# A graph kernel's spline passes: two of the 64 gathered tiles of a turn fetched row by row by SyncE and ScalarE

## The diff under test

In every spline pass, from the second turn on, GpSimd leaves out the last tile of the halves 1 and 3 of a turn. SyncE fetches that tile of half 1, ScalarE that of half 3: each brings the tile's 128 row numbers into one partition of SBUF (`row_places`), loads them 16 at a time into registers and issues 128 transfers of a single row of 128 bytes. ScalarE does 40, 40, 40 and 8 of its rows behind the four clears of a turn; SyncE does its 128 in a row. Each waits for its 128 rows and then raises a semaphore, for which VectorE waits before the last quarter of those halves.

```diff
--- before.py
+++ after.py
@@ -83,6 +83,8 @@
 BIG = 1.0e30
 TABLE_PARTS = ((0, 25), (25, 50), (50, 75), (75, NT))
 PARTS = len(TABLE_PARTS)
+FETCHERS = {1: "sp", 3: "act"}
+SHARES = (0, 40, 80, 120, 128)
 EPS = 1e-5
 assert ET * P >= E and NT % BT == 0 and BLOCKS % 2 == 0 and ET % P == 0 and HALVES * G == ET
 
@@ -167,6 +169,7 @@
         tilech = nodes[:, :].rearrange("p (c t) -> p c t", c=SCAL)
         all_src = nodes[:, (SCAL - 1) * ET:].bitcast(I32)
         all_attr = nodes[:, (SCAL - 4) * ET:(SCAL - 1) * ET]
+        row_places = {r: big[0:1, NP + WIN + P * n:NP + WIN + P * (n + 1)].bitcast(I32) for n, r in enumerate(FETCHERS)}
         xn = sb("xn", [P, NT, C])
         xc_flat = sb("xc", [P, NT * C])
         xc = xc_flat[:, :].rearrange("p (t c) -> p t c", c=C)
@@ -396,6 +399,10 @@
         gathered = {p: [sem(f"got_{p}{r}") for r in range(RING)] for p in TABLE if p not in SPLINE}
         quarter_in = [[sem(f"quarter_in{r}{s}") for s in range(SUBS)] for r in range(RING)]
         rows_in = [sem("rows_in0"), sem("rows_in1")]
+        places_held = sem("places_held")
+        places_in = {r: sem(f"places_in{r}") for r in FETCHERS}
+        row_in = {r: sem(f"row_in{r}") for r in FETCHERS}
+        rows_fetched = {r: sem(f"rows_fetched{r}") for r in FETCHERS}
         rows_out = [sem(f"rows_out{r}") for r in range(RING)]
         attr_in = [sem("attr_in0"), sem("attr_in1")]
         bas_ready = Signal(sem("bas_ready"), {}, lead=2, wide={"gin1": halves})
@@ -534,9 +541,51 @@
                 eng.sem_inc(asked_pool, 1)
 
 
-        def quarter_landed(eng, name, p, r, s, uses):
-
-            hold(eng, name, quarter_in[r][s], uses * (16 * SUB) + 16 * SUB * TURNS * SPLINE.index(p))
+        def by_rows(p, close, r, t):
+
+            return close and p in SPLINE and t == G - 1 and r in FETCHERS
+
+        def quarter_landed(eng, name, p, r, s, uses, close=False):
+
+            l = SPLINE.index(p)
+            if by_rows(p, close, r, s * SUB + SUB - 1):
+                hold(eng, name, quarter_in[r][s], uses * (16 * (SUB - 1)) + (16 + l * (16 * (SUB - 1) * TURNS + 16)))
+                hold(eng, name, rows_fetched[r], uses + l * (TURNS - 1))
+                return
+            hold(eng, name, quarter_in[r][s], uses * (16 * SUB) + 16 * SUB * TURNS * l)
+
+        class RowFetch:
+
+
+            def __init__(self, eng, r):
+                self.eng, self.r, self.loaded = eng, r, 0
+                self.regs = [eng.alloc_register(f"row{r}_{n}") for n in range(G)]
+
+            def places(self, p, turn):
+
+                eng, r, l = self.eng, self.r, SPLINE.index(p)
+                hold(eng, FETCHERS[r], u_ready.sem, u_ready.done(p, SUBS * (RING * turn + r - RING) + SUBS - 1))
+                e0 = turn * (RING * G * P) + (r * G + G - 1) * P
+                eng.dma_start(row_places[r], src_row.rearrange("p e -> (p e)")[bass.ds(e0, P)].unsqueeze(0))\
+                   .then_inc(places_in[r], 16)
+                hold(eng, FETCHERS[r], places_in[r], 16 * turn + 16 * (TURNS - 1) * l)
+                eng.sem_inc(places_held, 1)
+
+            def fetch(self, p, q0, q1):
+
+                eng, r = self.eng, self.r
+                for q in range(q0, q1):
+                    if q % G == 0:
+                        eng.load(self.regs, row_places[r][:, q:q + G])
+                    node = eng.snap(self.regs[q % G], min_val=0, max_val=N)
+                    eng.dma_start(rows(p, r)[q:q + 1, G - 1, :], TABLE[p][bass.ds(node, 1), :]).then_inc(row_in[r], 16)
+
+            def landed(self):
+
+                eng, r = self.eng, self.r
+                eng.wait_ge(row_in[r], 16 * P)
+                eng.sem_inc(row_in[r], -16 * P)
+                eng.sem_inc(rows_fetched[r], 1)
 
         def half_landed(eng, name, p, r, uses):
 
@@ -682,6 +731,9 @@
                         if j == 1 and q < len(STARTS) - 1:
                             load_segments(q + 1)
 
+            fetcher = RowFetch(sp, 1)
+            sp.sem_inc(rows_fetched[1], 1)
+
             def rest(close):
                 index_loads("gin1", close)
                 sp.wait_ge(counted, 1)
@@ -707,6 +759,12 @@
                                          (pen_b, dst_ext[2:2 + P * ET])):
                             sp.dma_start(dst.bitcast(I32), src.rearrange("(p e) -> p e", p=P)).then_inc(seg_in, 16)
                         sp.dma_start(pen_self.bitcast(I32), src_row).then_inc(seg_in, 16)
+                    if close and p in SPLINE:
+                        sp.wait_ge(stored, 16 * PARTS * (STORES.index(p) + 1))
+                        with sp.Fori(1, TURNS) as i:
+                            fetcher.places(p, i)
+                            fetcher.fetch(p, 0, P)
+                            fetcher.landed()
                     if not close or p == "gin2":
                         index_loads(p, close)
                     if p == "gin2" and close:
@@ -775,6 +833,8 @@
                     if not held:
                         hold(pool, "pool", idx_in[r], (use + 1) * 16 + 16 * ring_uses(p, close, r))
                     for t in range(G):
+                        if by_rows(p, close, r, t) and k >= RING:
+                            continue
                         tile = (DENSE[p] if near else 0) + k * G + t if held else 0
                         place = all_src[:, tile:tile + 1] if held else idx[:, r, t:t + 1]
                         pool.indirect_dma_start(
@@ -1300,12 +1360,24 @@
 
                 clear(1).then_inc(mom_zero.sem, 1)
                 clear(0).then_inc(mom_zero.sem, 1)
-                with act.Fori(0, HALVES // 2) as i:
-                    for h in range(2):
-
-                        k = 2 * i + h
-                        hold(act, "act", agg_ps.sem, agg_ps.done(p, k))
-                        clear(1 - h).then_inc(mom_zero.sem, 1)
+
+                def turn_(i, first=False, last=False):
+                    for r in range(RING):
+                        hold(act, "act", agg_ps.sem, agg_ps.done(p, RING * i + r))
+                        clear(1 - r % 2).then_inc(mom_zero.sem, 1)
+                        if r < RING - 1 and not first:
+                            fetcher.fetch(p, SHARES[r + 1], SHARES[r + 2])
+                            if r == RING - 2:
+                                fetcher.landed()
+                        if r == RING - 1 and not last:
+                            fetcher.places(p, i + 1)
+                            fetcher.fetch(p, SHARES[0], SHARES[1])
+
+                act.wait_ge(stored, 16 * PARTS * (STORES.index(p) + 1))
+                turn_(0, first=True)
+                with act.Fori(1, TURNS - 1) as i:
+                    turn_(i)
+                turn_(TURNS - 1, last=True)
 
             def collect():
 
@@ -1369,6 +1441,8 @@
                             dst = nodes[:, bass.ds(c * ET, ET)].rearrange("p (q r) -> p r q", r=RCH)
                         nc.scalar.activation(dst, src, ACT.Copy).then_inc(cturned.sem, 1)
 
+            fetcher = RowFetch(act, 3)
+            act.sem_inc(rows_fetched[3], 1)
             act.wait_ge(ones_set, 1)
             nc.scalar.activation(warm[:, :], work[:, C:C + 1], ACT.Copy)
             turn("x")
@@ -1623,7 +1697,7 @@
 
                 g, t0 = SUBS * k + s, s * SUB
                 if close:
-                    quarter_landed(dve, "dve", p, r, s, uses)
+                    quarter_landed(dve, "dve", p, r, s, uses, close=True)
                 if p == "apply":
                     hold(dve, "dve", sums_ready.sem, sums_ready.done(p, g - 2))
                     wts = tilech[:, 0:HEADS, bass.ds(k * G + t0, SUB)].rearrange("p h t -> p t h")
```

## The computation

```python
def _sconv(x, src, dst, basis, wi, W, R, b):
    z = jnp.einsum('nc,kco->nko', x, W)              # 64 kernels, 32 -> 32
    msg = 0
    for s in range(8):
        msg = msg + basis[:, s, None] * z[src, wi[:, s]]
    agg = jax.ops.segment_sum(msg, dst, num_segments=n)
    cnt = jax.ops.segment_sum(ones, dst, num_segments=n)
    return agg / jnp.clip(cnt, 1.0)[:, None] + x @ R + b

basis, wi = _basis(edge_attr_3)
x = _bn(_leaky(_sconv(x, src, dst, basis, wi, W1, R1, b1)) + patch_embs, g1, be1)
x = _bn(_leaky(_sconv(x, src, dst, basis, wi, W2, R2, b2)) + x, g2, be2)
x = _bn(_sconv(x, src, dst, basis, wi, W3, R3, b3) + x, g3, be3)
```

## The kernel as it stood

| | before |
|---|---|
| median of 3 runs | 19942.71 us (19913.14 to 20052.27) |
| profiled execution | 19951.55 us, span 19949.8 us |
| PE busy | 9358.4 us (47%) |
| PEld busy | 6037.0 us (30%) |
| DVE busy | 7068.4 us (35%) |
| ACT busy | 1836.0 us (9%) |
| POOL busy | 10294.8 us (52%) |
| DMA queue q0 (gathers) | 338944 packets, 197.81 MB, 6.3% of 16 engines |
| mean granted TensorE clock | 0.686 |
| spline gathers (L780, tab_sp) | x4992, 4727.3 us busy, 947 ns each, 7617.4 to 16782.3 us |

### One profiled run, no edit

The page is one execution under the profiler, slowest core; times in us unless marked ns, Lnnn a source line. Parts: engine busy times, 40 slices in busy tenths (PEclk is TensorE's granted clock), DMA queues, the critical chain, the costliest instruction groups (busy, mean ns, idle before and its releaser), DMA issues. The chain is left out here.

```text
span 19949.8 us, 188179 instructions
## 1 busy us (share of the span) xinstructions
PE 9358.4 (47%) x45542; PEld 6037.0 (30%) x45542; DVE 7068.4 (35%) x21441; ACT 1836.0 (9%) x1460; POOL 10294.8 (52%) x10674
## 2 busy tenths in 40 slices
PE   3444467774555554444444544454454454002224
PEld 1222222223333333333333333333333333002224
DVE  3333311112112114444444444444444445024436
ACT  3333310000000000000000000000000000000000
POOL 4444545545555554555553555554555553775551
PEclk6666667786776776666676677677677776556656
DMA  4444534444555551000000000000000000111111
GB/s 140 164 156 161 176 97 133 131 127 140 186 187 168 186 186 39 9 9 9 9 9 10 9 10 9 9 10 11 9 10 9 10 9 10 35 33 40 39 38 38
DMA packets 1034437, 1382.07 MB, mean 69 GB/s; under 512 B 318866, under 2 KB 477748, under 8 KB 1033909
## 3 DMA queue, kind: packets, MB, share of 16 engines
q10 hardware_dynamic: 550576, 1115.62, 15.9%
q0 software_dynamic: 338944, 197.81, 6.3%
q1 hardware_dynamic: 144518, 64.56, 1.5%
HBM read 1075.22 MB, written 302.01 MB: 69 GB/s over the span
## 5 line engine op out<-in xcount | busy, mean ns | idle before, releaser
L780 POOL DMA_INDIRECT work<-tab_sp,nodes x4992 | 4727.3, 947 | 4563.9 <-DVE work L1636 2737.3
L982 PE MATMUL ps<-work 128*128 128x192 f32 x9984 | 2780.4, 424 | 4409.3 <-DVE work L1636 2543.0
L982 PEld LDWEIGHTS ps<-work 128*128 128x128 f32 x9984 | 2082.1, 241 | 4985.1 <-DVE work L1883 3202.0
L1883 DVE TENSOR_TENSOR work<-work,ps 128x192 f32 x4992 | 1752.4, 351 | 3686.0 <-remote 2270.9
L780 POOL DMA_INDIRECT work<-tab_att,nodes x1664 | 1694.3, 1018 | 1104.3 <-issue 720.9
L780 POOL DMA_INDIRECT work<-tab_gcn,nodes x1664 | 1590.1, 956 | 1276.6 <-PE ps L876 703.3
L903 PE MATMUL ps<-nodes,work 128*96 128x384 bf16 (+1 forms) x6664 | 1974.7, 418 | 511.8 <-issue 295.7
L1714 DVE TENSOR_TENSOR big<-big,ps 32x12 f32 (+2 forms) x3936 | 619.1, 157 | 4056.0 <-remote 1633.4
L780 POOL DMA_INDIRECT work<-in_x,idx x1248 | 1234.0, 989 | 1261.7 <-PE ps L876 847.1
L967 PE MATMUL ps<-work,wk 128*32 128x144 f32 x10080 | 1813.5, 334 | 2.3 <-DVE work L1883 2.3
L1299 ACT ACTIVATE work<-zero 128x2496 f32<-128x2496 f32 x318 | 725.4, 2282 | 8109.3 <-remote 6261.5
(11 more groups left out here) (234 smaller groups left out, 6236.1 us busy)
## 6 DMA issues: line engine op xcount, KB each, us to landing
nodes<-counts_d ACTq DMA_DIRECT2D x468, 1056.0 KB
counts_d<-nodes ACTq DMA_DIRECT2D x104, 2376.0 KB
nodes<-counts_d ACTq DMA_DIRECT2D x144, 1320.0 KB
work<-counts_d ACTq DMA_DIRECT2D x117, 1056.0 KB
work<-tab_sp,nodes POOLq DMA_INDIRECT x4992
work<-edge_rows SPq DMA_DIRECT2D x112, 320.0 KB
edge_rows<-work ACTq DMA_DIRECT2D x104, 320.0 KB
work<-tab_gcn,nodes POOLq DMA_INDIRECT x1664
```

Source lines behind the costliest of these rows:

```text
L780: pool.indirect_dma_start(out=rows(p, r)[:, t, 0:ROW[p]], out_offset=None, in_=TABLE[p], in_offset=bass.IndirectOffsetOnAxis(ap=place, axi ...
L982: last = nc.tensor.matmul(moment_place(t), u0[:, s % 2, t % SUB, :], vb[:, t % AHEAD, :, :].rearrange("p k j -> p (k j)"), start=True, sto ...
L1883: v.tensor_tensor(to, to, got, ALU.add).then_inc(mom_added.sem, 1)
```

## On the chip

New time over old: 1.102, so slower.

The kernel after takes 22033.41 us (median of 10 runs) against 19979.75 us for the kernel before in the same session: ratio 1.102, 95% interval 1.0999 to 1.1042. The forecast was 20040 us, 19750 to 20550 us.

The account below looks back on a forecast made before the run. The prediction took the loop of VectorE and TensorE to bound the spline passes: gain 0 from fewer gathers, SyncE's rows off the path, a small loss from late clears and extra small transfers, giving 20040 us, range 19750 to 20550 us.

Parts of the forecast that it names:

- Removing 2 of 64 gathers a turn gains nothing.: Spline passes: 1.25 us less of GpSimd in two halves of four only makes its wait longer; gain 0.
- Gathering is not what bounds these passes: Spline passes: 16 gathers take 20 us of a 27.2 us half, then GpSimd waits 7.54 us for VectorE.
- that I can't name: Idle time in the spline passes' loop of VectorE and TensorE, which the profile calls remote; given no cause.
- SyncE needs 67 to 92 us of its 109: off the path.: SyncE in the spline passes: 128 row transfers fit in a turn of 109 us, so they cost nothing.
- A row costs 0.45 to 0.65 us: SyncE and ScalarE queues: estimated row cost; ScalarE's 40 rows take 18 to 26 us, 23 to 31 with loads and clear.
- its bad case: ScalarE's late clear in the spline passes: at 29 us, each such half loses about 2 us, some 450 us.
- 234 halves and 156 gathers: Spline passes: halves that a late clear could slow, and gathers removed, worth about 195 us were GpSimd the bound.
- The rival: Spline passes: VectorE's unnamed idle time comes from gathers and falls 3%: about 19690 us; faster by over 1%: 0.18.
- The 8,700 us: Unnamed idle time of VectorE, of which 3% was to fall with the gathers.

## Afterwards

### Why the prediction was wrong

The main cause: the change puts 128 rows a turn on each of two queues, three instructions a row, and while GpSimd's bursts of gathers are under way the queues of the other engines get through only a few instructions per us between them. The new instructions come at the cost of VectorE's and TensorE's: in a burst these two start 0.31 instructions per us together instead of 3.72, and a half of a spline pass (16 tiles) goes from 28.6 us to 35.7 us. Taking the bursts away shows that it needs them: with SyncE alone fetching its rows the kernel took 8.1% longer (20813.61 us against 19276.23 us), and with nearly all spline gathers left out the same rows cost 0.6% (16572.17 us against 16471.42 us).

Point by point.

- **"Removing 2 of 64 gathers a turn gains nothing."** Right. With those gathers left out and nobody fetching the rows the kernel took 1.0008 times its time before (0.9981 to 1.0034).
- **"Gathering is not what bounds these passes", since GpSimd waits 7.54 us a half for VectorE.** The wait is there, the conclusion is wrong, and this is the reading that hid the cause. With no gathers after the first turn the kernel took 0.819 of its time before, a half 16.9 us instead of 28.6 us. GpSimd's queue has slack, but its bursts hold the engines that it then waits for. Not all of the 18% could be had with the gathers in place, as 16 of them at 1.25 us already take 20 us a half. A small part is TensorE's clock, whose granted mean in the same 1000 us was 0.80 of full speed instead of 0.68, with TensorE busy for 79% instead of 49% of the time: its matmuls take 13.4 us a half instead of 14.0, an estimated 0.6 us of the 11.7.
- **The idle time of VectorE "that I can't name".** It was left out of the sum as if it were fixed. It is where most of the loss went: from 2270.9 us to 4646.5 us over the kernel at VectorE's additions of moments, and 1758 us more in all when its additions of products, where it fell, are counted in. The update times show it as the wait for TensorE's semaphore updates, which nearly cease in a burst and come out some 3 us after it has ended. A gather's own landing isn't it: GpSimd's gathers moved their bytes within about 2 us of their issue, up to three halves ahead of use, and VectorE hardly waits before it weighs the gathered rows (1.7 us over the changed kernel).
- **"SyncE needs 67 to 92 us of its 109: off the path."** This step failed: SyncE's instructions were put at nothing. SyncE alone fetching rows, with ScalarE as before, made the kernel 8.1% slower. VectorE waited 96.4 us for its rows, of 1537 us lost; its instructions were the load. With three increments of a semaphore in place of each row's instructions on both queues, and no row transferred, the kernel was still 6.1% slower than before. So six of the ten per cent come with instructions alone. The rest is shared between the transfers, their longer instructions and the late clear, which no run took apart.
- **"A row costs 0.45 to 0.65 us", so ScalarE's 40 rows, loads and clear take 23 to 31 us of 27.2.** The term was too high outside a burst (0.385 us) and far too low in one, where ScalarE started 6 rows in 18 us. A share of 40 rows took 33.58 us, and the clear behind it came 11.7 us after the product that it had to await. The mechanism, a clear behind the rows, was right: the waits for that clear sum to 929 us over the kernel, against 77 us before. ScalarE alone fetching rows made the kernel 9.7% slower, 1.5 points more than SyncE alone. So the forecast had the smaller part of the loss, at 450 us in its bad case, against 852 us more of these waits. Its 234 halves and 156 gathers count 26 turns a pass; the change acts in 25, which makes them 225 and 150 and alters nothing.
- **The rival, that VectorE's idle time comes from the gathers and falls with them by 3%.** Its first half was true: without the bursts that idle time is gone. Its second was not: with 3% of the gathers left out the kernel's time didn't fall. The 8,700 us of which it takes 3% is also no idle time of VectorE that a row shows: its unnamed waits at moments and products were 3361 us before; 3% of that is 101 us.

The forecast gave 0.35 to a loss of over 1%, but no term of its sum could make one of 2050 us.

One rule bears on the change: the Trainium skill, page Perfetto Trace Analysis, section DMA Optimizations, says that if generating descriptors is the bottleneck, balancing the transfers over SyncE, ScalarE and GpSimd may help. The trace doesn't meet its condition: before the change GpSimd waited for VectorE 295 times, 2683.8 us in 9000 us, and taking 150 gathers off it gained nothing.

The Trainium skill, page Trainium Architecture — The Big Picture, section What this means for kernel authors, says that the engines are independent processors and that one doesn't block another unless a semaphore is put between them. The measurements here differ and decide: with no semaphore between GpSimd's gathers and SyncE's increments, an increment of 17 ns took 680 ns while gathers were under way.

What stays open is what the queues share. Registers, moves, semaphore increments and transfers all slow down alike, so it isn't the transfer hardware alone. Nor is it a fixed number of steps: in a burst all engines together start 4.7 instructions per us before the change and 3.0 after it. That TensorE and VectorE start so few may in part be each waiting for the other. It may even be the writing of the trace's own records, since each instruction leaves one. The Trainium skill, page NOTIFIC — the notification-queue block, section 7.1, says that this block's internal pipeline holds producers back rather than lose a record. No run here is known to have had its records turned off, so that isn't tested: the median of the timed runs (22033.41 us) agrees with the profiled execution (21988.0 us), but each timed run has a span and a granted clock on record too. It also stays open why the kernel gains 18% when the bursts are taken away altogether and nothing measurable when 3% of the gathers are.

### What to carry to other kernels

Before work is moved to an "idle" queue, look at what the other queues' smallest instructions take while the busy one has its transfers under way: a 17 ns increment or a 29 ns move that shows 700 ns says that the queues aren't independent there, and then the number of instructions added counts more than the time they take alone. An engine that waits for another in every round can still be what makes the other slow; the test is a run with its work left out altogether, not the sign of its wait. And idle time whose releaser the profile can't name is to be tracked down before a forecast leaves it out: here, at the additions of moments, it was a quarter of the time of the passes, and the change doubled it.

### What the runs showed of the hardware

- Three queue instructions of 44, 29 and 222 ns make a row of 0.385 us. With the spline gathers left out, 128 single-row transfers of 128 bytes a turn on SyncE's queue and their landings cost the kernel 0.6%; two queues weren't tried so.
- In a burst of indirect gathers, one every 1.25 us, a queue instruction of SyncE or ScalarE, whatever its kind, takes or waits about 0.7 us at a time: the two started 1.10 and 0.75 instructions per us, against 7.8 outside on ScalarE's queue (three in 0.385 us). This starts about 4 us into the burst and ends about 3 us after the last gather.
- Semaphore updates from TensorE are held back in the same stretch and then come in a heap: 2.4 to 2.5 in one microsecond, against 0.02 to 0.06 per us in the last 8 us of a burst.
- GpSimd's own gathers keep their 0.947 us through all of this.
